# Merging the setup stage into the first attention stage of an eight-core transformer kernel

## The edit

The setup stage is gone. Its loads are issued inside the attention stage, each with its own semaphore, into tiles that the stage has no use for yet, with the first group's rows, contexts, key and query weights first. The first group's pieces run in the order keys, rows, queries, values. VectorE makes the lowest parts of that group's keys and queries, and ScalarE's queue stores its queries. The padding rows are copied from the SBUF tile that holds them; the mask goes through DRAM no more. The selector rows of the stacked keys are loaded instead of being written by ScalarE. The loads of the output weight, the gates and the tables of the position line come behind the store of the second group's keys; the feed-forward weights are loaded in the loop, at batches 2, 4 and 6, and their scales are taken at batches 4, 6 and 8 instead of 0, 6 and 10. In DRAM the rows and the first attention's contexts are laid out by group, so that a partition reads one run of 4,096 or 1,600 bytes instead of runs of 1,024 or 400.

```diff
-def stage_setup0(nc, ap, dram, keep, x_first, c_first):
...
-        loads = [
-            (keep["ident"][:, :], ap["ident"]), (causal[:, :, :], ap["causal"]), (io[:, :], ap["ones_ident"]),
-            (keep["mask"][:, :], ap["mask"]),
-            (gate_in[:, 0:2], ap["g_xattn"].rearrange("(a n) -> a n", a=1).to_broadcast([128, 2])),
-            (gate_in[:, 2:4], ap["g_ffn"].rearrange("(a n) -> a n", a=1).to_broadcast([128, 2])),
-            (keep["select"][STACK:STACK + 2 * HALF, :], ap["select"]),
-            (keep["bq"][:, :], ap["bq"]),
-            (keep["bk"][:, :], ap["bk"]),
-            (keep["bv"][:, :], ap["bv"].rearrange("(a n) -> a n", a=1).to_broadcast([T, D])),
-            (keep["bo"][:, :], ap["bo"].rearrange("(a n) -> a n", a=1).to_broadcast([T, D])),
-        ] + [(raw[w][:, :, :], ap[w].rearrange("(c p) n -> p c n", p=128)) for w in raw]
-        first = [(c_first[:, h, :, :], ap["ctxT"][h * 128:(h + 1) * 128, 0:G, 0:T]) for h in range(C)] + [
-            (x_first[:, :, :], ap["x"][0:G, :, :].rearrange("b q d -> q b d"))]
-        loads = loads[:5] + first + loads[5:]
-
-        with nc.Block() as block:
...
-            @block.scalar
-            def _(act):
-                act.dma_start(onehot[:, :], ap["onehot"]).then_inc(line_loaded, 16)
-                for dst, src in loads[1::2]:
-                    act.dma_start(dst, src).then_inc(loaded, 16)
-                act.wait_ge(line_mm, 1)
-                nc.scalar.copy(keep["line"][:, :], LP[:, 0:LINE]).then_inc(line_ready, 1)
-                act.wait_ge(loaded, 16 * len(loads))
-                for w in raw:
-                    nc.scalar.activation(keep[w][0][:, :, :], raw[w][:, :, :], ACT.Copy,
-                                         scale=DK ** -0.5 if w == "wq" else 1.0).then_inc(high_ready, 1)
-                nc.scalar.activation(keep["gates"][:, :], gate_in[:, :], ACT.Tanh).then_inc(gated, 1)
-
-            @block.vector
...
-                dve.wait_ge(loaded, 16 * len(loads))
-                dve.tensor_copy(keep["causal_rows"][:, :], causal[0:T, 0, :]).then_inc(built, 1)
-                dve.tensor_copy(keep["causal_rhs"][:, :, :], causal[:, 1:2, :].to_broadcast([T + 1, 4, T])).then_inc(built, 1)
-                dve.tensor_copy(keep["ones_ident"][:, :], io[:, :]).then_inc(built, 1)
-                dve.tensor_scalar(keep["bq"][:, :], keep["bq"][:, :], DK ** -0.5, None, ALU.mult).then_inc(built, 1)
-                for n, w in enumerate(raw):
-                    dve.wait_ge(high_ready, n + 1)
-                    dve.scalar_tensor_tensor(out=keep[w][1][:, :, :], in0=raw[w][:, :, :],
-                                             scalar=DK ** -0.5 if w == "wq" else 1.0, in1=keep[w][0][:, :, :],
-                                             op0=ALU.mult, op1=ALU.subtract).then_inc(built, 1)
-                dve.wait_ge(gated, 1)
...
+    FIRST_ORDER = (K0, K1, X0, X1, Q0, Q1, V0, V1)
+    kind = lambda j: (j // PIECES, FIRST_ORDER[j] if j < PIECES else j % PIECES)
+    place_of = lambda g, i: PIECES * g + (i if g else FIRST_ORDER.index(i))
...
+        thirds = lambda t, n: t[:, n * C * D:(n + 1) * C * D].rearrange("p (c n) -> p c n", c=C)
+        spare = w4["q"]["w_up"]
+        raw = {w: thirds(w4["q"]["w_down"], n) for n, w in enumerate(("wk", "wq", "wv"))}
+        raw["wo"] = thirds(spare, 0)
+        edge = C * D
+        causal = spare[0:T + 1, edge:edge + 2 * T].rearrange("p (a n) -> p a n", a=2)
+        io = spare[0:T + 1, edge + 2 * T:edge + 3 * T]
+        gate_in = spare[:, edge + 3 * T:edge + 3 * T + 4]
+        rel = spare[0:32, edge + 3 * T + 4:edge + 3 * T + 4 + H]
+        onehot = spare[0:32, edge + 3 * T + 4 + H:edge + 3 * T + 4 + H + LINE]
+        TABLES, BUILT = 3, 4
...
-        W_SCALES, W_START, W_STEPS = (0, 6, 10), 1, 4 * 4 * len(w_names)
+        W_LOADS, W_SCALES, W_START, W_STEPS = (2, 4, 6), (4, 6, 8), 5, 4 * 4 * len(w_names)
 
         def w_done(t):
 
-            return sum(3 if n % G > 1 else 1 for n in range(W_START, t))
+            return sum(4 if n % G > 1 else 1 for n in range(W_START, t))
...
+        def wait_lowest(eng, g, n):
+
+            if g == 0:
+                eng.wait_ge(lo_first, n + 1)
+            elif g > 0:
+                eng.wait_ge(lo_ready, 2 * (g - 1) + n + 1)
...
+        def store_parts(eng, name, parts, g, done):
+
+            eng.dma_start(dram[name][g].rearrange("a (m p) n -> p a m n", p=128), parts[g % 2][:, :, :, :])\
+                .then_inc(done[g % 2], 16)
+
+        def load_weight(eng, w):
+
+            eng.dma_start(raw[w], ap[w].rearrange("(c p) n -> p c n", p=128)).then_inc(w_here[w], 16)
...
-                        sp.dma_start(x[g % XSLOTS][:, :, :], ap["x"][G * g:G * (g + 1), :, :].rearrange("b q d -> q b d"))\
+                        sp.dma_start(x[g % XSLOTS][:, :, :], ap["x"][g])\
...
-                        wait_from_one(sp, piece_mm, PIECES * (g - 2) + V1 + 1)
+                        wait_from_one(sp, c_low, g - 1)
                         for h in range(C):
-                            sp.dma_start(c[g % 2][:, h, :, :], ap["ctxT"][h * 128:(h + 1) * 128, G * g:G * (g + 1), 0:T])\
+                            sp.dma_start(c[g % 2][:, h, :, :], ap["ctx0"][g, :, h, :, :])\
...
+                    if g == 0:
+                        return
                     if i == X1 and g < NG:
+                        wait_lowest(sp, g, 0)
+                        store_parts(sp, "k0", kp, g, k_stored)
                         load_c(g + 2)
                     if i == X1 and NG - 2 <= g < NG:
                         load_own(g - NG + 2)
-                    if i == X1 and g < NG:
-                        sp.wait_ge(lo_ready, 2 * g + 1)
-                        store_parts("k0", kp, g, k_stored)
                     if i == Q1 and g < NG:
                         load_parts("k0", ks, K_ORDER, g, k_stored, ks_loaded)
-                    if i == K1 + 1 and g > 0:
-                        sp.wait_ge(lo_ready, 2 * g)
-                        store_parts("q0", qp, g - 1, q_stored)
-                    if i == K1 + 2 and g > 0:
+                    if i == K1 + 1 and g > 1:
+                        wait_lowest(sp, g - 1, 1)
+                        store_parts(sp, "q0", qp, g - 1, q_stored)
+                    if i == K1 + 2 and g > 1:
                         load_parts("q0", qs, Q_ORDER, g - 1, q_stored, qs_loaded)
...
                 def load_pads(t):
                     u = t % SLOTS
 
                     wait_from_one(sp, st_mm, 4 * (t - SLOTS + 1))
-                    sp.dma_start(pad_rhs[u][T:T + 1, :, :], dram["mask_row"][t:t + 1, :].rearrange("a (b n) -> a b n", b=1)
+                    if t < SLOTS:
+                        sp.wait_ge(pads_built, 2 * (t + 1))
+                    sp.dma_start(pad_rhs[u][T:T + 1, :, :], pads[t:t + 1, :].rearrange("a (b n) -> a b n", b=1)
                                  .to_broadcast([1, 4, T])).then_inc(pad_loaded[u], 16)
-                    sp.dma_start(pad_lhs[u][T:T + 1, :], dram["mask_row"][t:t + 1, :]).then_inc(pad_loaded[u], 16)
+                    sp.dma_start(pad_lhs[u][T:T + 1, :], pads[t:t + 1, :]).then_inc(pad_loaded[u], 16)
...
+                sp.dma_start(x[0][:, :, :], ap["x"][0]).then_inc(x_here, 16)
+                sp.dma_start(keep["ident"][:, :], ap["ident"]).then_inc(ident_here, 16)
+                load_weight(sp, "wq")
+                sp.dma_start(keep["bq"][:, :], ap["bq"]).then_inc(b_here["bq"], 16)
+                sp.dma_start(keep["mask"][:, :], ap["mask"]).then_inc(mask_here, 16)
+                sp.dma_start(causal, ap["causal"]).then_inc(tables_here, 16)
+                sp.dma_start(io, ap["ones_ident"]).then_inc(tables_here, 16)
+                load_weight(sp, "wv")
                 load_c(1)
+                sp.dma_start(keep["bv"][:, :], ap["bv"].rearrange("(a n) -> a n", a=1).to_broadcast([T, D]))\
+                    .then_inc(b_here["bv"], 16)
                 load_x(1)
-                sp.dma_start(dram["line"], keep["line"][:, :]).then_inc(line_stored, 16)
+                for u in range(2):
+                    sp.dma_start(ks[u][STACK:ROWS, :, :].bitcast(U16), ap["select_bits"]).then_inc(select_here, 16)
                 sp.wait_ge(mask_neg, 1)
-                sp.dma_start(dram["mask_row"][:, :], pads[:, :]).then_inc(mask_stored, 16)
-                for g in range(2, XSLOTS):
-                    load_x(g)
-                sp.wait_ge(pads_built, 2 * SLOTS)
-                sp.wait_ge(mask_stored, 16)
-                for t in range(SLOTS - 1):
-                    load_pads(t)
-                for j in range(AHEAD):
-                    piece(j)
-                for n in w_names:
-                    sp.dma_start(w4["q"][n][:, :], ap[n]).then_inc(w_loaded, 16)
-                for tile, n in ((wk1, "wk1"), (wv1, "wv1")):
-                    sp.dma_start(tile[:, :, :], ap[n].rearrange("(c p) n -> p c n", p=128)).then_inc(w1_loaded, 16)
```

(171 more changed lines are left out.)

85 lines of the change are left out of this document (27 added, 58 removed).

## The computation

```python
# layer 0
x = x + tanh(g_xattn[0]) * xattn0(layernorm(x), ctx)   # 16 heads of 16, causal, keys with mask == 0 dropped
#   q = ln(x) @ Wq.T + bq; k, v = ctx @ Wk.T + bk, ctx @ Wv.T + bv (keys 0..99 of ctx)
#   softmax(q k / sqrt(16)) v @ Wo.T + bo
x = x + tanh(g_ffn[0]) * ffn0(layernorm(x))            # 4-bit block weights, 16-bit activations, SiLU gate
# layer 1
x = x + tanh(g_xattn[1]) * xattn1(layernorm(x), ctx)   # 361 keys, bias by relative position
x = x + tanh(g_ffn[1]) * (layernorm(x) @ sign(weight).T)
```

## The kernel as it stood

| what | value |
|---|---|
| time, median of three runs | 691.27 us (689.65 to 693.01) |
| the profiled execution | 692.54 us, span 689.2 us on its slowest core |
| busy, share of the span | PE 72%, DVE 70%, ACT 63%, POOL 34% |
| 0 to 20 us | PE busy 1.7 us |
| 20 to 52 us | PE busy 20.0 us |
| 52 to 69 us | PE busy 5.5 of 17 us, granted clock 0.67 |
| 69 to 103 us | PE busy 25.6 of 34 us, granted clock 0.73 and 0.80 |
| 138 to 207 us | PE busy 63.5 of 69 us, granted clock 1.00 |
| issue of the two gate loads on SyncE's queue | 4.05 and 1.46 us |

### Profiler output for the unedited kernel

How to read it: one execution, slowest core, us unless ns; L and a number is a source line. 1 busy time by engine, 2 the same in 40 slices (tenths; PEclk the granted TensorE clock), 3 DMA queues, 4 the chain that set the end, 5 groups by cost and what they waited for, 6 DMA issues and landing times. The chain is left out here.

```text
span 689.2 us, 13463 instructions; the slowest of 8 cores (683.4 to 689.2 us)
## 1 busy us (share of the span) xinstructions
PE 498.9 (72%) x4835; PEld 425.2 (62%) x4835; DVE 483.3 (70%) x1088; ACT 434.0 (63%) x751; POOL 232.4 (34%) x253
## 2 busy tenths in 40 slices
PE   0463869989899999989873999987620006678884
PEld 0462758878788888767652999976620006446662
DVE  0553378797978787666554576599999995577872
ACT  1641669878787878875552554698694864557551
POOL 0240245757566665412220001443301771420000
PEclk9986789999999999999995999999675557657996
DMA  5367957766676746632333200000142008374000
GB/s 133 100 135 162 240 118 161 157 140 146 147 157 150 180 111 154 141 66 85 90 100 116 78 0 1 1 1 0 39 92 70 0 0 161 72 152 91 8 8 12
DMA packets 55931, 65.01 MB, mean 94 GB/s; under 512 B 22998, under 2 KB 53179, under 8 KB 53947
## 3 DMA queue, kind: packets, MB, share of 16 engines
q1 hardware_dynamic: 53901, 62.77, 40.1%
q10 hardware_dynamic: 1966, 1.40, 1.0%
HBM read 46.20 MB, written 17.96 MB: 93 GB/s over the span
## 5 line engine op out<-in xcount | busy, mean ns | idle before, releaser
L877 DVE TENSOR_REDUCE b_S<-b_S 100x8 f32<-100x800 f32 x64 | 63.6, 994 | 31.0 <-PE b_S L539 31.0
L715 ACT CAST b_qs<-b_ST 16x400 bf16<-16x400 f32 x128 | 56.0, 483 | 41.9 <-PE b_ST L564 40.9
L73 PE MATMUL c_P<-late 128*128 128x400 f32 x288 | 60.6, 367 | 13.2 <-ACT up L1144 13.2
L73 PEld LDWEIGHTS c_P<-late 128*128 128x128 f32 x288 | 55.6, 201 | 17.8 <-ACT up L1144 15.8
L724 ACT ACTIVATE b_p<-b_ST 100x400 f32<-100x400 f32 x128 | 57.4, 500 | 8.7 <-PE b_ST L539 7.8
L998 POOL TENSOR_TENSOR b_rstd<-b_ve,neg_half 100x1 f32<-100x1 f32 x32 | 17.8, 557 | 118.4 <-DVE b_ve L908 118.3
L73 PE MATMUL c_P<-late,w_gate_high 128*128 128x400 f32 x192 | 53.0, 358 | 4.4 <-DVE late L1222 4.4
L536 PE MATMUL b_S<-b_pad_rhs,ones_ident 101*100 101x400 bf16 x128 | 44.5, 348 | 9.3 <-issue 9.3
L539 PEld LDWEIGHTS b_S<-b_ks,b_qs 96*100 96x100 bf16 x512 | 44.0, 131 | 6.5
L78 PE MATMUL c_P<-ident,part 128*128 128x128 f32 x5 | 1.9, 423 | 62.7 <-DVE part L1306 37.3
L539 PEld LDWEIGHTS b_ST<-b_qs,b_ks 112*100 112x100 bf16 x512 | 42.6, 127 | 6.2
(11 more groups left out here) (330 smaller groups left out, 1676.1 us busy)
## 6 DMA issues: line engine op xcount, KB each, us to landing
b_qs<-scratch_q SPq DMA_DIRECT2D x16, 400.0 KB, 7.6
scratch_k<-b_kp SPq DMA_DIRECT2D x8, 600.0 KB, 5.1
b_ks<-scratch_k SPq DMA_DIRECT2D x8, 600.0 KB, 6.7
scratch_q<-b_qp SPq DMA_DIRECT2D x8, 600.0 KB, 4.1
b_ks<-scratch_k SPq DMA_DIRECT2D x8, 400.0 KB, 8.0
b_qs<-scratch_q SPq DMA_DIRECT2D x16, 200.0 KB, 5.1
scratch_xn1T<-xnT SPq DMA_DIRECT2D x28, 100.0 KB
up<-scratch_xn1T SPq DMA_DIRECT2D x7, 400.0 KB, 7.0
```

What stands on the lines that cost most here:

```text
L73: last = nc.tensor.matmul(out, left[a](c), right[b](c), start=(n == 0), stop=(n == len(terms) - 1))
L715: nc.scalar.copy(qs[t // G % 2][STACK:ROWS, HALF * h + 4 * b:HALF * h + 4 * b + 4, t % G * T:(t % G + 1) * T], ST[(4 * t + 2 * h) % len(ST ...
L877: dve.tensor_reduce(top.rearrange("p (a j) -> p a j", a=2), SC[:, :, 0:4 * T].rearrange("p a (j n) -> p a j n", n=T), AX_X, ALU.max)\
```

## Expected

Ahead of the attention loop the core was taken as bound by loads and order, not an engine. Terms -15 (start) -9.3 (queries) +2 +3 -3, near -22.5, perhaps one more, led to 668 us, range 660 to 678.

## Timing with the edit

The edit saved 3.6% of the run time.

The changed kernel takes 667.05 us, median of four runs (666.38 to 668.78), against 692.14 us for the kernel before beside it (four runs, 689.65 to 694.33). The ratio is 0.9642, 95% interval 0.9623 to 0.9661: 3.6% faster. The profiled execution took 666.64 us; its slowest core had a span of 664.7 us (before 689.2). In some executions the cores of one half of the chip show a lower granted clock and the time is longer (two of the ten with the layout alone, 705.70 and 720.53 us); the ratios leave such executions out.

A forecast was written before the change was run, and what follows sets the result against it.

The forecast's parts named there:

- The start: Ahead of the attention loop: first projection at about 11 us instead of 25.79, from the setup's pace; counted as -15 us.
- The sixteen projection pieces: Ahead of the loop: they keep 31.5 us, plus about 2 for splitting the second group's contexts late; end at about 44.
- The first queries: Before the first scores: stored at about 25 us, there at about 41, hidden; TensorE's 9.3 us idle goes, scores near 44.
- Waiting for the loads of the gates: After the first scores start: the gates, issued later on a busy queue, are waited for; gives back about 3 us.
- VectorE's wait of 4.9 us for the feed-forward weights: VectorE's wait for these weights disappears; 3 us of the 4.9 counted as gain.
- The lead over the kernel before: In the loop: PE is busy 66.0 of 69 us, so the loop keeps its pace and the lead passes to the end.
- The forecast's danger: First eight batches: late group 1 keys and weights stall the loop by 25 us, ending at 694 us; slower given 0.02.

## Afterwards

### Why the prediction was right, and where a step of it was not

The measured outcome is 25.1 us less (692.14 to 667.05 us). Its main cause is the start: the setup stage had let no cast or projection begin before its last load, and the changed kernel works on each tile as that tile lands. The first projection moved from 25.79 to 11.42 us. With one gate put back on all these loads, and the rest of the change left in, it moved to 23.40 us (about 1.3 us of that being the load of ScalarE's function table, which fell behind the gate) and the kernel took 677.85 us, 10.8 us more. The other 2.4 us of the earlier start (25.79 to 23.40) are casts, barrier and layout together. The second part is the first queries' way: with their pieces last again, their lowest part on GpSimd and their store on SyncE's queue, the kernel took 674.86 us, 7.8 us more. The third is the feed-forward weights' loads: moved alone in the kernel before, they give 4.8 us. The layout in DRAM gives 1.9 us alone in the kernel before. The parts were undone in the changed kernel or done in the old one, so their sum, 25.3 us, is near the whole but is no exact account. Beside the runs of the first three parts the kernel before was itself 0.9 us faster (691.23 us), and by the ratios to it the first two parts come to 11.4 and 8.6 us. No run took the selector rows that are loaded, or the padding rows that skip DRAM, by themselves; what they give is not shown.

- **The prediction** was 668 us (660 to 678) with 0.95 on faster. It came to 667.05 us. Its terms add up to 22.3 us and not 22.5, which changes nothing.
- **The start: first projection at about 11 us, 15 us gained.** Right: 11.42, 14.4 us gained. It was estimated from the pace at which the setup's loads had landed.
- **The sixteen projection pieces of the first two groups, ahead of the loop, keep 31.5 us, plus 2.** Too long by 3.2 us: the whole lasts 30.3 us. The pause for the second group's contexts is there (3.69 us, to 27.25 us), but the kernel before had one of 2.35 us at the same place (to 43.25 us), already inside the 31.5, and TensorE's idle time in the stretch hardly grew (7.9 us against 7.7). TensorE was busy for 22.4 us instead of 23.8, with the granted clock at 0.89 instead of 0.84.
- **The first queries, stored at 25 us, are there at 41, hidden behind the pieces; first scores at 44.** Wrong: 47.02 us, with 5.35 us of TensorE idle left of 9.32. The store (issued at 23.98 us) and the 5.9 us from it to the load (6.3) were right. The step that failed is the reuse of 10.5 us from load to first use. That figure came from a query load issued 13.9 us behind the key load; here it is issued 1.9 us behind it, and it took 16.7. What came behind on the queue was not the reason: with it held back the load took 15.8 us and TensorE still idled 5.31 us. That it was the key load just ahead fits five kernels, but no run moved the key load. The Trainium skill, "DMA: Bandwidth & Descriptors", section "Issuing engines are not separate DMA queues", says that DMAs started by different engines run on the same 16 DMA engines and interleave. The trace agrees as far as it goes: the store issued on ScalarE's queue let the load follow after 6.3 us, where the same store on SyncE's queue had taken 5.9 before.
- **Waiting for the loads of the gates (and the output weight with them) gives back 3.** The wait came, the loss did not stay. ScalarE waited 2.93 us for the output weight and 1.07 us for the gates, and the first exponentials were ahead by 17.1 us only (74.25 to 57.14), 2.5 less than the scores; the second were ahead by 19.5 again (78.68 to 59.16). VectorE's second and third row maxima were 4.67 us apart (51.85 and 56.52 us), against 4.59 before (71.47 and 76.06). In the kernel before ScalarE had stood idle 2.24 us between these exponentials, for a projection, and that room took up the loss. It was a real hazard: with the queries handled as before, ScalarE waited 3.95 us for the output weight and 2.36 us for the gates, and the first layer norm was 6.9 us later where the first scores were only 4.1 us later.
- **VectorE's wait of 4.9 us for the feed-forward weights goes, 3 of it counted.** Too low. The wait and the scale computation behind it both left the path: the step between two row maxima, 79.85 to 89.45 us, became 79.23 to 82.72 us when only these loads and scales were moved in the kernel before, 6.1 us in the trace and 4.8 us in the time. The scales, taken at batches 4, 6 and 8, wait for nothing and the lead of 25.4 us stays through batches 4 to 6.
- **The lead over the kernel before passes through the loop to the end.** Right, nearly. It is 25.9 us at the first layer norm and 25.5 us at the last, and 24.5 us in the span. The forecast's danger, a stall of the first eight batches for the second group's keys and weights, did not come; the lead dipped by 1.7 us at batch 7 (25.4 to 23.7) and was back at batch 9. With the feed-forward weights' loads moved alone in the kernel before it dipped by 1.5 us at the same batch, so the dip goes with that part.

So the total was met as closely as it was by luck: two errors went against each other. The first scores were forecast 3 us too early, and gates and weights together were put at no gain where about 6 us were gained in the trace (the lead grew from 19.6 us at the first scores to 25.9 at the first layer norm).

The Trainium skill, "DMA: Bandwidth & Descriptors", section "Specifications", gives 512 B as the least transfer for full rate, with a read-modify-write below. The layout took the first contexts' runs from 400 to 1,600 bytes; put alone into the kernel before, it brought the packets under 512 B from 22,998 to 14,806. The sign agrees with that rule, but the gain is small here, 1.9 us (ratio 0.9973, 0.9953 to 0.9993), about what the first cast was earlier (18.07 against 19.69 us).

### What to carry to other kernels

A setup stage that waits once for all of its loads costs up to the difference between the first tile's landing and the last one's (8.4 and 19.5 us here, of which 10.8 us reached the time); put a semaphore on each load and issue in the order of first use. Before reusing a load's duration from a trace, look at what else was on the engines then: a 1.2 MB load took 9 to 10.5 us to its first use with no load of its size just ahead, and 16 to 17 us with one issued 1.9 us ahead. And where an engine does small work for two chains in program order, look for one chain waiting for the other's input: with the queries' lowest part on GpSimd, they were held there 5.0 us for a variance that they did not need.

### What was not expected of the hardware

Holding back the 0.6 MB store of the keys and the loads of the third group's rows and contexts and of the output weight (1.1 MB) behind the query load moved the first scores, counted from the load's issue, only from 16.7 to 15.8 us: transfers issued later on the same queue took little from one issued before them, while behind another load issued 1.9 us ahead it took 5 to 8 us longer than in the kernels where that load was issued 11.8 us or more ahead.

TensorE's granted clock in the gap before the scores was 0.75 with 5.3 us of idle and 0.68 with 9.3 us, and in the first 2 us of the scores it was 0.50, the lower of its two levels, in both. With the single gate put back, where the idle was 0.83 us, it was 1.00 there, and the first score products took 0.34 us each; behind 5.35 us of idle, in the changed kernel, they took 0.54.
